# A two-layer conditioned transformer on eight cores: q and k rows of three attention jobs turned by transposing DMAs, with new loads, banks and orders

**Profile.** The page is one execution under the profiler, slowest core; times in us unless marked ns, Lnnn a source line. Parts: engine busy times, 40 slices in busy tenths (PEclk is TensorE's granted clock), DMA queues, the critical chain, the costliest instruction groups (busy, mean ns, idle before and its releaser), DMA issues.

```text
span 200.5 us, 4028 instructions; the slowest of 8 cores (196.9 to 200.5 us)
## 1 busy us (share of the span) xinstructions
PE 179.0 (89%) x1548; PEld 116.3 (58%) x1548; DVE 142.3 (71%) x373; ACT 111.2 (55%) x210; POOL 37.4 (19%) x53
## 2 busy tenths in 40 slices
PE   7489878899999899999789999989979988979993
PEld 3134444343565487875649778754745435768882
DVE  4364799997999978574668787775789962576144
ACT  2051292669993846573676235379853887648120
POOL 8184125042555000003030000010000410030000
PEclk9969999969999999999999999999999999999999
DMA  6899994230005760000000000000000000000002
GB/s 134 180 314 275 375 262 154 68 93 2 3 0 163 260 211 3 0 0 0 3 0 0 3 0 0 3 0 3 3 0 0 5 0 3 0 0 0 3 26 78
DMA packets 8658, 13.18 MB, mean 66 GB/s; under 512 B 2356, under 2 KB 5944, under 8 KB 8640
## 3 DMA queue, kind: packets, MB, share of 16 engines
q1 hardware_dynamic: 8216, 12.90, 21.7%
q10 hardware_dynamic: 424, 0.04, 0.2%
HBM read 12.40 MB, written 0.53 MB: 65 GB/s over the span
## 4 chain that ended last, share of the span: by engine, by line
PE 44%; issue 19%; DVE 17%; ACT 7%; DMA 5%; SPq 4%; POOL 1%; POOLq 0%; DVEq 0%; ACTq 0%
DVE neg_max L813 8%; PE pV L1010 6%; DMA x<-in_x 5%; PE pF L1055 4%; PE pX L998 4%; PE pF L1068 4%; SPq L349 4%; PE pF L1059 2%; PE pS L1055 2%; PE pS L945 2%; PE pS L983 2%; PE pX L921 2%; DVE rope_c L780 2%; ACT probs L553 1%; PE pS L970 1%
## 5 line engine op out<-in xcount | busy, mean ns | idle before, releaser
L553 ACT ACTIVATE probs<-pX 128x512 f32<-128x512 f32 x64 | 35.7, 598 | 8.4 <-PE pX L998 8.1
L813 DVE TENSOR_REDUCE neg_max<-pS 128x2 f32<-128x512 f32 x44 | 29.4, 683 | 2.2 <-PE pT L983 1.5
L1055 PE MATMUL pF<-h_f,w_fc 128*128 128x256 f16 x160 | 24.0, 273 | 0.0
L998 PE MATMUL pX<-qT,kT 64*128 64x256 f16 x128 | 18.8, 276 | 2.7 <-ACT probs L553 1.7
L865 PE MATMUL pV<-idle 128*128 128x512 f16 x53 | 17.1, 441 | 1.1 <-DVE idle L582 1.1
L1010 PE MATMUL pV<-probs,v_ones 128*32 128x256 f32 x256 | 17.6, 400 | 0.2 <-ACT probs L553 0.2
L983 PE MATMUL pS<-kT,qT 64*128 64x256 f16 x88 | 15.2, 275 | 1.9 <-DVE neg_max L813 1.5
L1055 PEld LDWEIGHTS pF<-h_f,w_fc 128*128 128x128 f16 x160 | 15.7, 98 | 1.8
L467 POOL TENSOR_TENSOR xb<-x,gate 128x512 f32<-128x512 f32 x4 | 5.0, 1268 | 60.3 <-DVE x L723 60.3
L1068 PE MATMUL pF<-w_fo,hidden 128*128 128x256 f32 x64 | 15.5, 387 | 0.0
L1059 PE MATMUL pF<-h_f,w_fc 128*128 128x256 f16 x80 | 15.3, 273 | 0.0
(11 more groups left out here) (197 smaller groups left out, 384.6 us busy)
## 6 DMA issues: line engine op xcount, KB each, us to landing
stage_fc<-in_fc SPq DMA_DIRECT2D x6, 512.0 KB, 14.9
stage_qkv<-in_qkv SPq DMA_DIRECT2D x4, 384.0 KB, 7.2
hidden<-in_ada SPq DMA_DIRECT2D x1, 1536.0 KB, 14.5
w_fo<-in_fo SPq DMA_DIRECT2D x1, 1024.0 KB, 14.7
stage_fc<-in_fo SPq DMA_DIRECT2D x2, 512.0 KB, 7.5
gate<-gates_dram SPq DMA_DIRECT2D x2, 512.0 KB, 4.6
probs<-in_t SPq DMA_DIRECT2D x1, 512.0 KB, 3.8
rope_c<-in_t SPq DMA_DIRECT2D x2, 256.0 KB, 7.5
```

The lines of the kernel that those rows point to most:

```text
L553: act.activation(probs[:, n % PRING].rearrange("p k t -> p (k t)"), pX[n % 2][:, :], ACT.Exp, scale=SCALE).then_inc(sem("b_exp"), 1)
L813: dve.tensor_reduce(neg_max[:, t, 2 * p + e:2 * p + e + 3:2], tiles(use_bank(("score", n))[:, :]), AX.X, ALU.max, negate=True).then_inc(se ...
L998: ins = pe.matmul(pX[n % 2][:, k * TOK:(k + 1) * TOK], kT[s][rows, n // 2, k * P:(k + 1) * P], qT[s][rows, n // 2], start=True, stop=True)
L1055: pe.matmul(dst, w[:, e, k, rows], x16[:, 0, k], start=False, stop=False)
```

**Timings so far.**

| what | us |
|---|---|
| time, median of 3 (lowest to highest) | 203.39 (202.65 to 203.89) |
| the profiled execution's own time | 202.69 |
| its span on the slowest core (core 4) | 200.5 |
| spans of the eight cores | 196.9 to 200.5 |
| TensorE busy | 179.0 (89%) |
| VectorE busy | 142.3 (71%) |
| ScalarE busy | 111.2 (55%) |
| GpSimd busy | 37.4 (19%) |

**Reference program.**

```python
# layer 0: rmsnorm, rotary positions, 16 heads of 16, SwiGLU
tp = swiglu(time_emb @ w_t1 + b_t1) @ w_t2 + b_t2
shift1, scale1, shift2, scale2 = split(tp, 4)
h = rmsnorm(x, g1) * (1 + scale1) + shift1
x = x + mha_rope(h, w_qkv, b_qkv, w_ao, b_ao)
h = rmsnorm(x, g2) * (1 + scale2) + shift2
a, gate = split(h @ w_fc + b_fc, 2)               # 256 -> 2 x 1024
x = x + (a * silu(gate)) @ w_fo + b_fo
# layer 1: layernorm, padding mask, GELU, gated residuals
shift_a, scale_a, gate_a, shift_m, scale_m, gate_m = split(silu(c) @ ada_w.T + ada_b, 6)
h = layernorm(x) * (1 + scale_a) + shift_a
x = x + gate_a * mha_masked(h, qkv_w, qkv_b, proj_w, proj_b, mask)
h = layernorm(x) * (1 + scale_m) + shift_m
x = x + gate_m * (gelu(h @ fc1_w.T + fc1_b) @ fc2_w.T + fc2_b)
```

**Change tried.**

- In jobs 1, 2 and 3 `turn` 0 to 3 and `keep` 0 to 3 are gone. SyncE issues eight transposing DMAs per job, four for each half of the tokens, from the q and k rows in SBUF straight to `kT` and `qT`. `turn` 4 to 7 stay.
- In the feed-forward of layer 0 the bias of the value half is added by VectorE in the multiplication that it does anyway, and its bias matmul goes. In the q/k/v step the bias matmul comes last instead of first.
- The refinement of the reciprocal root takes two steps in place of three (one operation per token tile, then one), with a factor of -0.5 moved into the scaling after it.
- The first sequence's rows are loaded ahead of the second conditioning weight.
- Steps 2 and 3 of the last f feed-forward write to two other PSUM banks.
- The tables of order are new for all engines. Among other things ScalarE squares the second sequence's rows after the first sequence's `h` steps, and GpSimd leaves one of the two low parts of the first q/k/v weight to VectorE.

```diff
@@ -49,6 +49,7 @@
 GROUPS = 4
 NFC = (2 * HT, HT)
 FC_STEPS = (HT, HT // 2)
+DMA_JOBS = (1, 2, 3)
 
 
 
...
-        c00.tanh.0 c00.t1tanh.0 a00.sq.0 a00.sq.1 w00.qkv.0 w00.qkv.1 a01.sq.0 a00.h.1 a00.h.0 a01.sq.1
-        a00.hi.0 a00.v.0 a00.hi.1 w00.fc.0 a00.keep.0 a00.keep.2 a00.keep.4 b00.exp.0 b00.exp.1 a00.keep.5
...
+        a00.sq.0 a00.sq.1 c00.tanh.0 c00.t1tanh.0 w00.qkv.0 w00.qkv.1 a00.h.1 a00.h.0 a00.hi.0 a01.sq.0
+        a01.sq.1 a00.hi.1 a00.v.0 a00.keep.0 a00.keep.2 a00.keep.4 b00.exp.0 b00.exp.1 a00.keep.5 b00.exp.2
+        b00.exp.3 b00.exp.4 b00.exp.5 a00.keep.6 b00.exp.6 b00.exp.7 w00.fc.0 b00.exp.8 a00.keep.7 b00.exp.9
...
     "Pool": """
-        c00.bias.0 a00.pow.0 w00.qkv.0 w00.qkv.1 a01.pow.0 w00.fc.0 b00.xb.0 w00.fc.1 w00.fc.2 w00.fc.3
-        b01.xb.0 f00.xb.0 f00.pow.0 b10.xb.0 a10.pow.0 f01.xb.0 f01.pow.0 a11.pow.0 f10.xb.0 b11.xb.0
-        f10.pow.0 g11.xb.0 g11.pow.0
+        a00.pow.0 c00.bias.0 w00.qkv.0 a01.pow.0 b00.xb.0 w00.fc.0 w00.fc.1 w00.fc.2 b01.xb.0 w00.fc.3
+        f00.xb.0 f00.pow.0 b10.xb.0 a10.pow.0 f01.xb.0 f01.pow.0 a11.pow.0 f10.xb.0 b11.xb.0 f10.pow.0
+        g11.xb.0 g11.pow.0
     """,
 }
...
@@ -281,6 +279,10 @@
 
         on_bank, proj_bank = [pV, pX[1]], [pX[0], pV]
 
+        def fc_out(stream, layer, n):
+
+            return (pF + [pT, pF[0]])[n] if stream == "f" and layer else fc_bank[stream][n % 2]
+
         def use_bank(use):
             return score_banks[USES.index(use) % 3]
 
@@ -317,6 +319,15 @@
                 return stage_fc[:, n], [w[:, e, n % 2, cols] for e in range(2)]
             return stage_fc[:, 2 + n], [w[:, e, 4 * n:4 * n + 4].rearrange("p k n -> p (k n)") for e in range(2)]
 
+        def by_dma(job):
+            return sum(j < job for j in DMA_JOBS)
+
+        def by_pe(job):
+            return job - by_dma(job)
+
+        def turned_base(job):
+            return 8 * by_pe(job) + 4 * by_dma(job)
+
         def fc_base(job):
 
             return FC_STEPS[0] * min(job, SEQS) + FC_STEPS[1] * max(job - SEQS, 0)
@@ -340,6 +351,15 @@
         def after(eng, name, n):
             if n > 0:
                 eng.wait_ge(sem(name), n)
+
+        def rows_free(eng, job):
+
+            after(eng, "a_rows_turned", turned_base(job))
+            if by_dma(job):
+                for half in range(2):
+                    eng.wait_ge(sem(f"a_kT{half}"), 16 * TT * by_dma(job))
+                    for t in range(TT):
+                        eng.wait_ge(sem(f"a_qT{half}{t}"), 16 * by_dma(job))
 
         block = ctx.enter_context(nc.Block())
 
@@ -354,12 +374,25 @@
             def load_plain(name, layer):
                 load(weights[name, layer][:], a[f"{name}{layer}"].rearrange("(k p) n -> p k n", p=P), f"{name}{layer}_in")
 
+            def turn_by_dma(job):
+                s = job % SEQS
+                for t in range(TT):
+                    sp.wait_ge(sem("a_rows"), 4 * job + 2 * (t + 1))
+                    if t == 0:
+                        after(sp, "b_done", TT * (job - 1))
+                    for half in range(2):
+                        pairs = slice(PAIRS // 2 * half, PAIRS // 2 * (half + 1))
+                        heads = slice(HEADS // 2 * half, HEADS // 2 * (half + 1))
+                        for dst, src, signal in ((kT, k_rows, f"a_kT{half}"), (qT, q_rows, f"a_qT{half}{t}")):
+                            sp.dma_start_transpose(dst[s][:, pairs, t * P:(t + 1) * P],
+                                                   src[:, t, heads].rearrange("p h c -> p (h c)")).then_inc(sem(signal), 16)
+
             load(w_t1, a["t1"].rearrange("(k p) n -> p k n", p=P), "t1_in")
+            load_x(0)
             for n in range(2):
                 for k in range(KT):
                     load(w_t2[k][:, n], a["t2"][k * P:(k + 1) * P, n * 2 * D:(n + 1) * 2 * D], f"t2_{n}{k}_in")
                 if n == 0:
-                    load_x(0)
                     for k in range(KT):
                         load(stage_qkv[:, k], a["qkv0"][k * P:(k + 1) * P], f"qkv0_{k}_in")
                     load(rope[:], a["rope"].rearrange("(t p) c -> p t c", p=P), "rope_in")
...
@@ -384,6 +417,7 @@
             for k in range(KT):
                 load(stage_qkv[:, k], a["qkv1"][k * P:(k + 1) * P], f"qkv1_{k}_in")
 
+            turn_by_dma(1)
             sp.wait_ge(sem("w_fc0_lo"), 4)
             for k in range(KT):
                 load(stage_fc[:, k], a["fc1"][k * P:(k + 1) * P], f"fc1_{k}_in")
@@ -399,6 +433,8 @@
             for s in range(SEQS):
                 load(gate[:, s].rearrange("p g d -> p (g d)"), gates_dram[s].rearrange("l c -> (l c)").partition_broadcast(P),
                      f"gate{s}_in")
+            turn_by_dma(2)
+            turn_by_dma(3)
             for s in range(SEQS):
                 for t in range(TT):
...
@@ -533,14 +569,14 @@
                         if job == 0:
                             act.wait_ge(sem("rows_made"), 3)
 
-                        after(act, "a_rows_turned", 8 * job)
+                        rows_free(act, job)
                     for part, cols, again, lo in row_parts(n):
                         act.activation(part[:, :, 0:again + 1:again],
                                        by_heads(src[:, cols]).unsqueeze(2).to_broadcast([P, HEADS, 2, HD]),
                                        ACT.Copy, scale=scale).then_inc(sem("a_rows_hi"), 1)
                 elif kind == "keep":
                     dst, src = kept(s, n)
-                    act.wait_ge(sem("a_rows_turned"), 8 * job + n + 1)
+                    act.wait_ge(sem("a_rows_turned"), turned_base(job) + n + 1 - (4 if job in DMA_JOBS else 0))
                     if n == 0:
 
                         after(act, "b_done", TT * (job - 1))
@@ -567,7 +603,7 @@
                     act.wait_ge(sem(f"{stream}_fc"), fc_base(job) + n + 1)
                     if n >= 2:
                         act.wait_ge(sem(f"{stream}_glo"), n - 1)
-                    src = fc_bank[stream][n % 2][:, :]
+                    src = fc_out(stream, layer, n)[:, :]
                     hi = parts16[stream][0][:, 2 * n:2 * n + 2].rearrange("p a t -> p (a t)")
                     act.activation(wide[stream][:, n % 2], src, ACT.Gelu_apprx_tanh).then_inc(sem(f"{stream}_gelu"), 1)
                     act.activation(hi, src, ACT.Gelu_apprx_tanh).then_inc(sem(f"{stream}_gelu"), 1)
...
@@ -688,17 +724,18 @@
 
                 r = rs[st]
                 dve.wait_ge(sem(f"{st}_pow"), job + 1)
-                own.link(dve.tensor_tensor(r[:, 3], r[:, 2], r[:, 2], ALU.mult))
-                own.link(dve.scalar_tensor_tensor(out=r[:, 3], in0=r[:, 3], scalar=-0.5, in1=r[:, 1], op0=ALU.mult,
-                                                  op1=ALU.mult))
-                own.link(dve.scalar_tensor_tensor(out=r[:, 4], in0=r[:, 3], scalar=1.5, in1=r[:, 2], op0=ALU.add,
+                for t in range(TT):
+                    y = r[:, 2, t:t + 1]
+                    own.add(dve.tensor_scalar(r[:, 3, t:t + 1], r[:, 1, t:t + 1], y, y, ALU.mult, ALU.mult))
+                own.settle()
+                own.link(dve.scalar_tensor_tensor(out=r[:, 4], in0=r[:, 3], scalar=-3.0, in1=r[:, 2], op0=ALU.add,
                                                   op1=ALU.mult))
 
             def norm(st, layer, s, t):
                 r = rs[st][:, 4, t:t + 1]
                 src = source[st, layer][s]
                 if layer == 0:
-                    ins = dve.tensor_scalar(xn[st][:, t], src[:, t], r, None, ALU.mult)
+                    ins = dve.tensor_scalar(xn[st][:, t], src[:, t], r, -0.5, ALU.mult, ALU.mult)
                 else:
                     ins = dve.tensor_scalar(xn[st][:, t], src[:, t], mv[st][:, t, 0:1], r, ALU.subtract, ALU.mult)
                 ins.then_inc(sem(f"{st}_xn"), 1)
...
@@ -837,8 +874,9 @@
                                                  sem("f_silu"), 1)
                 elif layer == 0:
                     dve.wait_ge(sem("f_silu"), done)
-                    dve.tensor_tensor(hid["f"][:, n], pF[n % 2][:, 0:TOK], work["f"][:, n % 2, 0:TOK], ALU.mult).then_inc(
-                        sem("f_hid"), 1)
+                    dve.scalar_tensor_tensor(out=hid["f"][:, n], in0=pF[n % 2][:, 0:TOK], scalar=b_col[:, FC0_B + n:FC0_B + n + 1],
+                                             in1=work["f"][:, n % 2, 0:TOK], op0=ALU.add, op1=ALU.mult).then_inc(
+                                                 sem("f_hid"), 1)
                 else:
                     dve.wait_ge(sem(f"{stream}_gelu"), 2 * (n + 1))
                     two = slice(2 * n, 2 * n + 2)
@@ -929,8 +967,6 @@
                 elif kind == "qkv":
                     if n == 0:
                         weights_ready("qkv", layer, s)
-                        if job == 0:
-                            pe.wait_ge(sem("bias_split"), 1)
                         for k in range(KT):
                             pe.wait_ge(sem(f"a_h{k}"), job + 1)
```

(84 more changed lines are left out.)

122 lines of the change are left out of this document (44 added, 78 removed).

**Outcome.** Slower: a run takes 6.3% more time than it did.

The change takes 215.97 us (median of 4, 215.32 to 217.12) where the kernel before took 203.27 us beside it: 1.063 times as long, 95% interval 1.058 to 1.069. The profiled execution took 217.12 us, its slowest core has a span of 214.8 us, and the spans of the eight cores lie between 210.0 and 214.8 us.

What follows compares the result with a forecast made beforehand. TensorE, busy 89% of the span, was taken to bound the kernel's middle. The sum was 203.4 - 3 - 5 - 0.5 + 3 = 197.9 us, given as 198.0, 8 times in 10 between 191.0 and 206.5 us.

Steps and rivals of the forecast that it cites:

- The start: Start of the kernel up to the first scores: new order, earlier load, shorter root and less GpSimd work gain 3 us.
- The work taken from TensorE: Twelve transpose steps in jobs 1 to 3 (5.4 us) and sixteen bias passes (nearer 2 us) go; perhaps 5 us count.
- The DMAs: Transposing DMAs, 0.8 to 1.2 us each, delay first scores 2 to 4 us in jobs 1 and 3; 3 us lost.
- The banks of the last feed-forward: The last feed-forward's own PSUM banks gain some 0.5 us.
- The rival: Transposing DMAs take 2.5 us or more, stalling each job 6 us: near 209 us; slower by over 1% given 0.20.

**Why the prediction was wrong.**

The forecast was 198.0 us, between 191.0 and 206.5 us, faster. The kernel took 215.97 us, 6.3% more than before.

**The main cause.** The transposing DMAs are the larger part of the loss. Each holds the one queue for 1.31 us and lands 2.5 us after its start, and the first score of a job needs five of the eight, so TensorE stood 9.7 us at the first scores of jobs 1 to 3, and VectorE and ScalarE behind it. With four DMAs of 256 KB per job in place of eight of 128 KB, which hold the queue for 1.23 to 1.35 us each, the undisturbed cores took 203.6 us in place of 211.0 us: the number of instructions is what costs. The same DMAs put alone into the kernel before, in its own orders, cost 21 us (223.5 us). The new tables of order are the second part. With them and the turns on TensorE, near their former places, the kernel took 207.8 us, 2.8% or 5.6 us more than before; against that kernel the DMAs add 3.5% of 203 us, 7.1 us. With the old tables and all the new operations the undisturbed cores took 198.8 us beside 198.9 us, so in the old orders no operation is to blame. The split of 7.1 and 5.6 us is not sharp. In the kernel with the turns back, job 2's copies stand behind a feed-forward step for which VectorE waits 2.98 us, and the change has no such copies; so 5.6 us may be too much for the orders, and 7.1 us too little for the DMAs. Nor do the two simply add: in the old orders the waits at the first scores were 13.5 us in place of 9.7 us, which is 4 of the 14 us that the DMAs cost more there, and the rest is open.

**The start, forecast as 3 us gained.** The forecast took ScalarE's wait of 5.63 us for the second sequence's rows, which is gone, and counted 3 us all the way to the first scores. On the slowest cores the first k rows of job 0 were ready 3.6 us earlier (24.0 against 27.7 us), but the first row maximum came only 0.4 us earlier. TensorE takes its steps in order, and the matmuls of the second conditioning now stand before the last q/k/v step; on this core they wait 2.54 us for a 1.5 MB weight. That wait is on three of the eight cores only. The failed step is the size of the term, which was read from one core, the one where those rows came last: over the eight cores the median of the first scaling moved by 1.6 us and that of the first row maximum by 0.9 us (30.1 to 29.1 us). Moving the conditioning matmuls behind q/k/v brought no time (206.9 against 206.7 us).

**The work taken from TensorE, forecast as 5 us gained.** Of the two parts, sixteen bias passes and twelve steps of turns, the first brought nothing: with all the new operations in the old orders the undisturbed cores took 198.8 us beside 198.9 us. For the turns no run shows the gain apart from the DMAs that replace them. With four DMAs per job, which still keep TensorE waiting 4.5 to 5.1 us at the first scores, the kernel is 1.1 us below the one with the turns on TensorE (203.6 against 204.7 us).

**The DMAs, forecast as 3 us lost.** This is the step that failed most. The price of one was put at 0.8 to 1.2 us and is 1.31 us, and the first scores were to come 2 to 4 us later in jobs 1 and 3: behind the rows they came 2.1 and 3.3 us later. That was right for each wait. What failed is the overlap: less was to be lost in job 2, where feed-forward steps lie between, and part of the rest was to be hidden. Job 2's first score came 3.3 us later as well (6.3 against 3.1 us behind the rows, with 2.70 us of idle TensorE), which makes 8.7 us in three jobs. Measured as a whole, saved work included, the DMAs made the kernel 7.1 us slower or more, where the sum had them, with the work saved, 2 us faster. The sum also had no term for TensorE's clock, which fell to its 1.2 GHz level after each wait. The granted clock was 0.67 in the 6.8 us from the first score of job 1, right after a wait of 4.34 us. The Trainium skill, page "TensorE: Matmul & The Clock Gate", part 1, says that the array's clock falls to half when it has been idle; this trace agrees. With idle matmuls in the waits the clock stayed at 2.4 GHz and the kernel took 213.6 us, 1.5 to 2.4 us less. These idle matmuls also held the three first scores back by 3.8 us together, so the clock may cost up to some 6 us, an estimate from these two numbers.

**The banks of the last feed-forward, forecast as 0.5 us gained.** From the last attention residual to the last residual it took 23.4 us before (175.0 to 198.4 us) and 23.5 us after (189.2 to 212.7 us). Nothing was gained.

**What the sum did not hold.** It had no term for the new tables of order, which are the largest part of the change's text. They cost at most the 5.6 us above. 2.1 to 2.4 us of these lie in job 1's preparation: statistics and normalising behind the row maxima, and the second rotary sum behind the first rows, so that the second tile's rows came 4.1 us after the first, not 1.3 us. The traces show a place for more, though no run tests it: in job 2 the first row maximum came 8.1 us behind the last rows with the turns on TensorE in the new orders, 3.5 us in the kernel before, and in these 8.1 us are the 2.98 us for which VectorE waits before its copies. One attempt at another place, a turn and two transposed scores moved ahead of two feed-forward steps, made the kernel 4 us slower.

**The rival.** The strongest way to the other side was named as DMAs of 2.5 us or more, with about 209 us. The side was right. A DMA took half of that on the queue; 2.5 us is the time to its landing.

**What to carry to other kernels.**

On a queue that takes its transfers in order, price a chain by the number of instructions up to the one that is waited for, and merge transfers before changing anything else: here half as many of twice the size gave back 7.4 us. The Trainium skill, page "DMA: Bandwidth & Descriptors", section "Rules for kernel authors", says to coalesce many small transfers into one large one; the run with merged transposes agrees. Read a wait on several cores before it is priced: at the start the slowest cores showed 3.6 us at the first k rows, where the medians of eight cores show 1.5 us. And when a change brings new orders for all engines, give the orders a term and an uncertainty of their own: run the new operations in the old order, and the old operations in the new one, before either is judged. Steps that are put back into a new order need their old neighbours too, or the test kernel gets a wait that neither kernel has.

**What was not expected of the hardware.**

- A transposing DMA from SBUF to SBUF held SyncE's queue for 1.27 us at 128 KB and for 1.34 us at 256 KB; issue to landing was 2.5 and 3.3 us. A plain 128 KB store landed in 1.7 us.
- Keeping TensorE at full clock through three waits, by 60 idle matmuls, brought only 1.5 to 2.4 us net. About 17 us of the change's profiled core lay at the half level in and behind these waits, but the idle matmuls themselves delayed the three first scores by 3.8 us.
